# Dense stage of a two-layer GNN: LayerNorm scaling split between VectorE and ScalarE by lane

### What is the reference?

```python
def reference(x, src, dst, edge_type_4, ...):            # x: 50000 x 128, 12500 edges
    h = relu(layernorm(x)); x = x + gat(h, src, dst)       # a first layer, on the edges
    h = relu(layernorm(x)); features = h                   # a second layer:
    for _ in range(3):                                     # STEPS
        a = segment_sum((h @ W_et[type].T + b_et[type])[src], dst)
        r = sigmoid(a@Wir + bir + h@Whr + bhr)
        z = sigmoid(a@Wiz + biz + h@Whz + bhz)
        n = tanh(a@Win + bin + r * (h@Whn + bhn))
        h = (1 - z) * n + z * h
    gate = sigmoid(concat(h, features) @ i_w.T + i_b)
    return x + gate * (h @ j_w.T + j_b)
```

### What was edited?

The scaling of lanes 0 and 1 goes to VectorE: two blocks of 125x128 behind each of units 8 to 11, and 8 blocks in the set-up. ScalarE keeps lanes 2 and 3, whose scaling now stands behind gates 0 and 1; in units 8 to 11, and ahead of the last tanh, it scales nothing. The one semaphore becomes two, one for each engine.

```diff
+        def normed(g, l):
+            return (d_normed_dve if l < 2 else d_normed_act), g * 2 + (l % 2 + 1)
...
-                pe.wait_ge(d_normed, lane(g, l))
+                pe.wait_ge(*normed(g, l))
...
@@ vector
+            def half_norm(g, par, q):
+                l, half = (q - NORM_AT) // 2, (q - NORM_AT) % 2
+                X = Xd[:, par * LANES + l, :, :, :]
+                dve.wait_ge(d_rstd, g + 1)
+                for j in range(half * J // 2, (half + 1) * J // 2):
+                    ins = v.tensor_scalar(X[:, j, 1, :], X[:, j, 0, :], rstd[:, l, j:j + 1], shift[:, l, j:j + 1],
+                                          ALU.mult, ALU.add)
+                if half:
+                    ins.then_inc(d_normed_dve, 1)
...
             dve.sem_inc(parts_ready, 1)
+            for q in range(NORM_AT, GU):
+                half_norm(0, 0, q)
             dve.wait_ge(wse_mm, 1)
...
                             dense_stats(g + 1, 1 - par, s * LANES + l - STATS_AT)
+                        if s * LANES + l >= NORM_AT and not last:
+                            half_norm(g + 1, 1 - par, s * LANES + l)
@@ scalar
                         dense_unit(g, par, s, l)
-                        if s * LANES + l >= NORM_AT and not last:
-                            half_norm(g + 1, 1 - par, s * LANES + l)
-                if not last:
-                    dense_norm(g + 1, 1 - par, 2)
                 tanh_of(g, STEPS - 1, LANES - 1)
                 if not last:
                     feature_copy(g + 1, 1 - par, 0)
...
-                    if l == 1 and not last:
-                        dense_norm(g + 1, 1 - par, LANES - 1)
+                    if l < 2 and not last:
+                        dense_norm(g + 1, 1 - par, l + 2)
...
-            for l in range(LANES):
+            for l in (2, 3):
                 dense_norm(0, 0, l)
```

More of the change, by code:

```diff
@@ L301, in gnn_kernel @@
         d_rstd = sem("d_rstd")
-        d_normed = sem("d_normed")
+        d_normed_act = sem("d_normed_act")
+        d_normed_dve = sem("d_normed_dve")
         d_x_turned = sem("d_x_turned")
@@ L488, in store_pairs @@
             def store_pairs(g, par, l):
-                alone(sp, d_normed, lane(g, l), sp_passed)
+                alone(sp, *normed(g, l), sp_passed)
                 move_rows(sp, pair_tiles[g * LANES + l, :, :],
@@ L627, in dense_rstd @@
                 pool.wait_ge(d_stat, (g + 1) * LANES)
-                need(pool, d_normed, g * LANES)
+                need(pool, d_normed_act, g * 2)
+                need(pool, d_normed_dve, g * 2)
                 flat_lanes = lambda ap: ap.rearrange("p l j -> p (l j)")
@@ L1200, in feature_copy, with dense_norm @@
                 a.activation(Fd[:, par * LANES + l, :], banks[6][:, 0:T], ACT.Relu).then_inc(d_feat, 1)
-            def norm_blocks(g, par, l, blocks):
+            def dense_norm(g, par, l):
                 X = Xd[:, par * LANES + l, :, :, :]
                 act.wait_ge(d_rstd, g + 1)
-                for j in blocks:
+                for j in range(J):
                     ins = a.activation(X[:, j, 1, :], X[:, j, 0, :], ACT.Identity, bias=shift[:, l, j:j + 1],
                                        scale=rstd[:, l, j:j + 1])
[L1209 to L1220, removed]
+                ins.then_inc(d_normed_act, 1)
             def tanh_of(g, s, l):
```

### What does the profiler show before the change?

One profiled execution on the slowest core, in us unless ns is written; L12 is line 12 of the kernel. 1 busy time (PEld: TensorE's weight loads), 2 busy tenths in 40 slices (PEclk: granted clock), 3 DMA queues, 4 the chain that ended last, 5 costly groups with the idle time before them and its releaser, 6 DMA issues. The chain is left out here.

```text
span 2482.8 us, 37109 instructions
## 1 busy us (share of the span) xinstructions
PE 2140.2 (86%) x7934; PEld 1326.3 (53%) x7934; DVE 1834.6 (74%) x3214; ACT 1497.4 (60%) x2703; POOL 1618.7 (65%) x1478
## 2 busy tenths in 40 slices
PE   5898999999999999999946666579988997888886
PEld 3565555655655655565524333346655665555544
DVE  5666766777777777777647888869987997776665
ACT  5777777788788778878736566635542443222222
POOL 3336676667667667666278888478847773667665
PEclk9999999999999999999966666689998999999998
DMA  4446544544544444444334444312211222111221
GB/s 119 129 134 124 125 123 131 137 130 131 145 133 134 139 132 124 138 139 132 101 104 132 134 133 133 101 49 60 59 48 47 61 60 52 39 49 50 50 56 41
DMA packets 263792, 251.79 MB, mean 101 GB/s; under 512 B 67112, under 2 KB 203329, under 8 KB 263738
## 3 DMA queue, kind: packets, MB, share of 16 engines
q1 hardware_dynamic: 203490, 206.22, 28.9%
q0 software_dynamic: 59200, 44.60, 8.2%
q10 hardware_dynamic: 1048, 0.40, 0.1%
HBM read 84.79 MB, written 166.80 MB: 101 GB/s over the span
## 5 line engine op out<-in xcount | busy, mean ns | idle before, releaser
L740 POOL TENSOR_TENSOR arena<-arena 128x500 f32<-128x500 f32 x300 | 374.5, 1252 | 369.4 <-ACT arena L1245 357.0
L1462 PE MATMUL bank<-arena 128*128 128x500 f32 x1200 | 540.4, 586 | 3.3 <-DVE arena L968 3.3
L812 POOL DMA_INDIRECT work<-h_rows,h_idx x300 | 398.5, 1328 | 102.6 <-issue 86.7
L1462 PEld LDWEIGHTS bank<-arena 128*128 128x128 f32 x1200 | 212.6, 191 | 189.2 <-issue 166.4
L953 DVE SCALAR_TENSOR_TENSOR bank<-bank,bias_h,arena 128x500 f32<-128x500 f32 x300 | 222.1, 740 | 101.2 <-PE bank L1462 45.3
L1610 PE MATMUL bank<-work,Wet 128*128 128x500 f32 x600 | 264.3, 583 | 6.5 <-DVE work L1106 6.5
L1240 ACT ACTIVATE arena<-bank,bias_g 128x500 f32<-128x500 f32 x300 | 204.3, 681 | 78.9 <-PE bank L1468 62.0
L964 DVE SCALAR_TENSOR_TENSOR bank<-arena,bank 128x500 f32<-128x500 f32 x300 | 203.0, 677 | 63.1 <-ACT bank L1226 62.4
L1457 PEld LDWEIGHTS bank<-ident,arena 128*125 128x125 f32 x1200 | 176.9, 188 | 130.4 <-issue 91.5
L1245 ACT ACTIVATE arena<-bank,bias_g 128x500 f32<-128x500 f32 x300 | 204.5, 682 | 54.0 <-DVE bank L964 29.3
L1361 ACT ACTIVATE step_parts<-arena 128x500 fp32r (+1 forms) x75 | 46.6, 621 | 307.0 <-PE bank L1647 306.1
(11 more groups left out here) (198 smaller groups left out, 4979.9 us busy)
## 6 DMA issues: line engine op xcount, KB each, us to landing
h_rows<-arena SPq DMA_DIRECT2D x100, 448.0 KB
h_rows<-arena SPq DMA_DIRECT2D x200, 224.0 KB
arena<-in_x SPq DMA_DIRECT2D x100, 224.0 KB
out<-arena SPq DMA_DIRECT2D x100, 224.0 KB
h_rows<-work SPq DMA_DIRECT2D x75, 224.0 KB
work<-slot_type SPq DMA_DIRECT2D x25, 250.0 KB, 4.2
work<-slot_dst SPq DMA_DIRECT2D x24, 250.5 KB, 3.5
h_rows<-zero_rows SPq DMA_DIRECT2D x25, 224.0 KB
```

The source lines that it names most:

```text
L740: p.tensor_tensor(Keep[:, l % 2, :], Zg[:, l % 2, :], Fd[:, par * LANES + l, :] if s == 0 else Hd[:, l, :], ALU.mult).then_inc(d_keep, 1)
L812: p.indirect_dma_start(HG[:, b, j * D:(j + 1) * D], None, h_rows[t], bass.IndirectOffsetOnAxis(ap=(h_idx if t else h0_idx)[:, k:k + 1], ax ...
L1462: return m.matmul(out_bank, Whh[:, k, :], Hd[:, l, :], start=True, stop=True)
```

### How long did it take before?

| what | us |
|---|---|
| median of 3 runs | 2479.12 (2478.77 to 2481.0) |
| profiled execution's own time | 2484.68 |
| its span | 2482.8 |
| TensorE matmul busy | 2140.2 (86%) |
| VectorE busy | 1834.6 (74%) |
| ScalarE busy | 1497.4 (60%) |
| GpSimd busy | 1618.7 (65%) |
| VectorE idle before L964 until ScalarE's tanh (L1226) | 62.4 over 300 operations |

### Did it help?

The kernel now needs 0.95% more time.

The kernel after takes 2504.4 us (median of 5 runs, 2496.64 to 2509.23), the kernel before 2479.12 us beside it. The ratio is 1.0095, with a 95% interval of 1.0074 to 1.0117: slower by 25 us, where 49 us faster was forecast.

The account below looks back on a forecast made before the run. The prediction took TensorE to bound the dense stage. From 2479 us it took 50 us for the transitions and 3 us for the set-up, and added 4 us for later stages: 2430 us, 2414 to 2456 in 8 cases of 10.

Parts of the forecast that it names:

- TensorE's one real gap waits for ScalarE's six blocks; without them it closes: Dense stage, ahead of each group's second `turn_in`: removing six ScalarE scaling blocks brings last tanh and copies 2.3 us earlier.
- the sum: Forecast's addition of gains and losses; its dense-stage part was 24 transitions times 2.1 us, 50 us.
- The lane-2 scaling behind gate 0 opens no new gap: Dense stage: four blocks, about 1.6 us, delay lane 1's copies, but TensorE has some 3 us of other work.
- In the set-up the first copies come 3 us forward: Set-up: ScalarE scales 8 blocks instead of 16, bringing the first copies 3 us forward, VectorE being idle there.
- VectorE's two blocks take 0.45 us a unit, and 0.2 us a group is lost: Units 8 to 11: two added blocks cost VectorE about 0.45 us a unit, partly inside tanh waits; 0.2 us lost a group.
- The other side: Dense stage: TensorE without pause gets the lower clock, costing more than the gain, near 2500 us; slower by over 0.2%: 0.05.
- Later stages give back 4 us: After the dense stage: 4 us taken off the gain, since the low granted clock may fall on other work.

### Why was the prediction wrong?

**The main cause of the slowdown is VectorE's instruction stream, which the prediction did not look at.** With the change, VectorE's loop over pairs of groups grew from 273 to 291 instructions and starts 16 later, and it is fetched again in every round: 36 instruction packets of 8192 bytes between 400 and 1100 us, against 1 before. At each of the ten returns to the loop's head VectorE stands idle for 1.9 to 3.3 us instead of 0.63 us, 27.9 us in all against 6.3. That is 21.6 us more, of a loss of 25 us. TensorE also did more of its work at the lower clock: the mean granted clock in the dense groups fell from 0.989 to 0.982, an estimated 8 us. How these two, and the gap ahead of `turn_in` that shrank by 0.2 us a group, add up to the 25 us is not shown. Three kernels show the cause. The kernel before with only satisfied waits added, so that VectorE's list has the length and place it has after the change, took 2508.53 us against 2480.33 for the kernel before beside it (ratio 1.0107), with the same 36 packets. The kernel after with 40 more instructions ahead of the loop had 1 packet and the time of the kernel before (ratio 1.0003). The kernel before with 42 more ahead of its loop had 1 packet and lost nothing (ratio 1.000). So it is not the number of instructions. The same loop of 291 is refetched at one start and not at another 40 instructions later, so the start decides there; whether the length matters by itself is not shown, as the loop of 273 was not run at the start of the kernel after. The Trainium skill, Runtime: NRT & Kernel Launch, section "Instruction fetch mechanics", says that a taken branch to a target outside the two pages held forces a fetch before execution goes on; the trace agrees in the stall at the branch back, 882.56 to 885.66 us, and in the packet at 883.6 us inside it, and its packets are 8192 bytes where the page has 16 KiB blocks. Exactly which starts and lengths are refetched stays open: my own reckoning of the place, which expected a refetch in the kernel before padded by 42, failed.

**"TensorE's one real gap waits for ScalarE's six blocks; without them it closes": right in kind, a little large in size.** With the lane-2 scaling alone moved behind gate 0 the kernel took 2455.17 us (ratio 0.9886), and the idle time before `turn_in` fell from 60.4 to 26.3 us. With ScalarE's part of the change and VectorE's scaling left out, that wait was gone from all 24 transitions, TensorE was busy 198.8 of 200 us and the ratio was 0.9851. The 24 groups from the first to the last took 1121.0 us instead of 1163.9, so 1.8 us a transition where the sum had 2.1.

**"The lane-2 scaling behind gate 0 opens no new gap": right.** In those same two kernels TensorE waited for no copy of lane 1.

**"In the set-up the first copies come 3 us forward": right.** They came 2.5 us forward, at 20.99 instead of 23.48 us.

**"VectorE's two blocks take 0.45 us a unit, and 0.2 us a group is lost": this step failed, and with it the forecast of a gain.** The term of 0.2 us a group measured 1.7 us. The kernel after without the refetch took 2489.09 us, and with VectorE's scaling left out as well 2447.46 us, 41.6 us less over 24 transitions. The term had been priced by the spacing of bn_stats. A pair of scaling operations took 0.60 us alone, 0.86 to 0.90 us in 60 of the 100 units, 1.60 us across one of GpSimd's multiplications, and 2.4 us in unit 8 of 20 groups, in the group looked at across a gather and a multiplication. VectorE had no room for this: its idle time until ScalarE's tanh, which was to take in a part of the cost, fell from 62.4 to 0.8 us, and ScalarE's tanh now waited 31.8 us for VectorE instead of 1.1. The last pair of lane 1 came late, and TensorE waited 2.1 us for VectorE where it had waited 2.4 us for ScalarE. That took back nearly all of the 2.1 us a group that the sum counted on. With bn_stats of the same blocks in the place of the scaling operations, 273 to 295 ns each, the ratio was 0.985; with the scaling operations and no refetch it was 1.0003. So the stretching beside GpSimd, not two more operations a unit, is what cost the gain. The Trainium skill, SBUF — State Buffer, section "Who interferes with whom", says that a VectorE tensor_scalar in a two-port mode and a GpSimd operation exclude each other for a whole instruction; the trace agrees in that the pair with a multiplication of 1.24 us inside it ended 0.09 us behind that multiplication, after 1.60 us. That these operations ran in such a mode is not shown.

**The other side was named wrongly.** The prediction's way to "slower" was a TensorE without pauses whose clock falls. The kernels in which it ran almost without pause (busy 198.2 to 198.9 of 200 us) had a granted clock of 1.00 from 600 to 1000 us; it was the kernels with the longer waits at the head of VectorE's loop that had 0.97 to 0.98.

**"Later stages give back 4 us": not seen.** In the fastest kernel, the one with bn_stats in place of the scaling operations, the last group's `shift` came at 1134.5 instead of 1176.2 us, 41.7 us earlier, and the profiled span was 41.8 us shorter. In the kernel after it came 22.6 us later, and the span was 19.1 us longer.

### What carries over to other kernels?

Work moved into an engine's loop is also code: count the loop's instructions before and after, look at the instruction queue's packets and at the engine's wait at the loop's head, and try some satisfied waits ahead of the loop before the idea itself is blamed. Price an operation that goes to VectorE by rows of that same operation beside GpSimd's work, not by another of the same shape. And test the halves of a change alone: here the reordering on ScalarE alone gave 1.1%, and with the move to VectorE on top none of it was left, even without the refetch (ratio 1.0003).

### What did the runs show of the hardware that was not expected?

- Adding 40 instructions outside the loop made a kernel faster: the ratio to before fell from 1.0095 to 1.0003.
- Once refetched, VectorE's loop of 291 instructions cost five 8192-byte packets a round and 2.2 us more of idle time at each return to its head; the kernel took 25 us longer over ten returns.
- A tensor_scalar of 125x128 f32 took 332 ns at least, 342 at the median and 2190 at most; in unit 8 of 20 groups the first one took 2150 to 2190 ns. A bn_stats of the same input took 273 to 295 ns in all of its 200 uses, in the same units beside the same GpSimd work.
